# A gated attention and expert kernel: a new order of each attention step on all engines, and all low parts of expert weights subtracted by VectorE

**Profiler page.** One profiled execution on the slowest core, in us unless ns is written; L12 is line 12 of the kernel. 1 busy time (PEld: TensorE's weight loads), 2 busy tenths in 40 slices (PEclk: granted clock), 3 DMA queues, 4 the chain that ended last, 5 costly groups with the idle time before them and its releaser, 6 DMA issues. The chain is left out here.

```text
span 394.4 us, 6321 instructions
## 1 busy us (share of the span) xinstructions
PE 325.8 (83%) x1642; PEld 252.8 (64%) x1643; DVE 236.0 (60%) x686; ACT 137.5 (35%) x264; POOL 132.4 (34%) x149
## 2 busy tenths in 40 slices
PE   3977988798959899759908896988999999729997
PEld 3545566666747578558706585766787877628775
DVE  3176558576596366994593657754455556336673
ACT  3344554556433634621403143212322322202221
POOL 4230236325273143826300752572322332300000
PEclk9999898889995989965957999999999999959999
DMA  5790030300003031311101442474333334076971
GB/s 174 227 348 2 2 91 18 106 2 0 2 0 106 0 122 41 106 57 57 54 14 41 137 161 83 148 240 162 126 113 118 111 108 138 14 256 235 285 221 67
DMA packets 28815, 42.31 MB, mean 107 GB/s; under 512 B 3499, under 2 KB 23415, under 8 KB 28792
## 3 DMA queue, kind: packets, MB, share of 16 engines
q1 hardware_dynamic: 19712, 25.29, 21.1%
q0 software_dynamic: 4656, 12.66, 8.5%
q10 hardware_dynamic: 4424, 4.08, 3.0%
HBM read 26.21 MB, written 17.65 MB: 111 GB/s over the span
## 5 line engine op out<-in xcount | busy, mean ns | idle before, releaser
L1515 PE MATMUL ps<-w_parts,xs_hi 128*128 x312 | 97.2, 411 | 8.2 <-DVE xs_lo L1109 8.0
L1515 PEld LDWEIGHTS ps<-w_parts,xs_hi 128*128 128x128 f32 x312 | 54.8, 190 | 21.8 <-issue 13.4
L509 POOL TENSOR_TENSOR w_parts<-w_copy,w_parts 128x512 fp32r<-128x512 f32 x24 | 32.4, 1348 | 86.3 <-ACT w_copy L634 86.3
L1515 PE MATMUL ps<-w_parts,xs_lo 128*128 x156 | 48.9, 395 | 0.0
L721 ACT ACTIVATE xs_hi<-ps 128x256 fp32r<-128x256 f32 x39 | 14.9, 383 | 96.8 <-PE ps L1505 88.5
L823 DVE TENSOR_REDUCE row_max<-ps 128x8 f32<-128x512 f32 x32 | 22.0, 686 | 43.1 <-PE ps L1347 40.0
L517 POOL DMA_INDIRECT routed_x<-xm,place_id x32 | 32.8, 1024 | 19.4 <-DVE place_id L928 10.2
L1109 DVE TENSOR_TENSOR xs_lo<-ps,xs_hi 128x256 fp32r<-128x256 f32 x39 | 16.5, 424 | 37.9 <-ACT xs_hi L721 37.9
L554 POOL DMA_INDIRECT routed_g<-k_wide,return_id x20 | 19.4, 972 | 53.7 <-DVE return_id L1127 52.5
L1374 PEld LDWEIGHTS ps<-v_blk,probs_t 128*128 128x128 f32 x256 | 35.0, 219 | 1.1 <-issue 1.1
L1374 PE MATMUL ps<-v_blk,probs_t 128*128 128x34 f32 x256 | 35.0, 297 | 0.3 <-ACT probs_t L651 0.3
(11 more groups left out here) (206 smaller groups left out, 555.1 us busy)
## 6 DMA issues: line engine op xcount, KB each, us to landing
w_rows<-routed_g SPq DMA_DIRECT2D x16, 512.0 KB, 4.7
w_rows<-in_L_ffn_W SPq DMA_DIRECT2D x7, 1024.0 KB, 5.3
bo_wide<-routed_x SPq DMA_DIRECT2D x20, 130.0 KB, 2.0
v_blk<-routed_x SPq DMA_DIRECT2D x19, 130.0 KB, 2.1
x_all<-in_x SPq DMA_DIRECT2D x4, 512.0 KB, 7.7
out<-qo_t ACTq DMA_DIRECT2D x16, 128.0 KB, 3.7
routed_x<-w_rows ACTq DMA_DIRECT2D x8, 130.0 KB
setup_rows<-in_L_ffn_W SPq DMA_DIRECT2D x1, 1024.0 KB, 5.4
```

Source lines behind the costliest of these rows:

```text
L509: nc.gpsimd.tensor_tensor(w1_lo[:, e, m, cols], w1_copy[:, k % 2], w1_hi[:, e, m, cols].bitcast(F32), ALU.subtract).then_inc(w1_lo_ready, 1)
L1515: last = nc.tensor.matmul(bank, xpart[:, s, d], wpart[:, bass.ds(e, 1), d, w].rearrange("p o n -> p (o n)"), start=(k == 0 and d == 0), st ...
```

**Old kernel.**

| | before |
| --- | --- |
| time, median of 3 (lowest to highest) | 393.96 us (391.39 to 397.31) |
| time of the profiled execution | 396.17 us |
| span of the profiled execution | 394.4 us |
| TensorE matmul busy | 325.8 us (83%) |
| VectorE busy | 236.0 us (60%) |
| ScalarE busy | 137.5 us (35%) |
| GpSimd busy | 132.4 us (34%) |
| from 30 to 190 us (the attention steps): TensorE, VectorE, ScalarE, GpSimd busy | 135.76, 107.41, 71.19, 64.84 us |
| the same 160 us: mean granted TensorE clock | 0.86 |
| from 220 to 330 us (inside the expert tiles): TensorE, VectorE busy | 101.14, 63.24 us |
| the same 110 us: mean granted TensorE clock | 1.00 |

**Computes.**

```python
# x: 2 x 1024 x 256, ctx: 2 x 64 x 256; D = 256, 16 heads of 16, 8 experts, 2 per token, H = 512, all float32
Q, K, V = layernorm(x) @ Wq.T + bq, ctx @ Wk.T + bk, ctx @ Wv.T + bv        # split into 16 heads
attn = softmax(where(causal, Q @ K.T / sqrt(16), -inf))                     # row s of 1024 sees keys 0..min(s, 63)
x = x + tanh(g_xattn[0]) * ((attn @ V) @ Wo.T + bo)
n = layernorm(x)
gate = softmax(n @ Wg.T)
val, idx = top_k(gate, 2)
val = val / (val.sum(-1) + 1e-9)
for e in range(8):                                                         # only the two chosen experts count
    a, b = split(n @ W1[e].T + b1[e], 2)                                   # 512 and 512
    y = y + ((a * sigmoid(b)) @ Wo2.T + bo2) * comb[..., e:e + 1]
return x + tanh(g_ffn[0]) * y
```

**Modification.** Every engine's list of work inside an attention step is put in a new order. VectorE's scaling of a tile's attention output (`weigh`) moves from the next step into the tile's own step, and so do the residuals. All 24 early low parts are subtracted by VectorE straight from PSUM bank 5; ScalarE's copies to SBUF and GpSimd's subtractions are gone, and bank 5 is free again only when VectorE has subtracted (`w1_lo_ready` in place of `w1_copied`). The three tables `W1_HEAD`, `W1_MIDDLE` and `W1_END` say in which step and at which place each group is turned. Two `power` calls of GpSimd and two `moments` move. Behind the steps VectorE computes the first routing table before the late low parts and not after them, and `route(2)` moves into the first expert tile. In the expert tiles TensorE turns the tokens of the next tile ahead of both halves of a product and no longer between them, and the register load of the expert's number follows that.

```diff
 GROUPS = 4
 
 EARLY_GROUPS = (EXPERTS - 2) * 4
-W1_FIRST = {(0, 2): 1, (0, 3): 3, (1, 0): 5, (1, 1): 7, (1, 2): 9, (1, 3): 11, (2, 0): 13, (2, 1): 15, (2, 2): 17, (2, 3): 19,
-            (3, 0): 20, (3, 1): 22}
-W1_SECOND = {(0, 1): 0, (0, 2): 2, (0, 3): 4, (1, 0): 6, (1, 1): 8, (1, 2): 10, (1, 3): 12, (2, 0): 14, (2, 1): 16, (2, 2): 18,
-             (3, 0): 21, (3, 1): 23}
-FOLDS = {(0, 0): 0, (0, 2): 1, (1, 0): 2, (1, 2): 3, (2, 0): 4, (2, 3): 5, (3, 2): 6, (3, 3): 7}
+
+W1_HEAD = {(0, 3): 3, (1, 3): 11, (3, 1): 21}
+W1_MIDDLE = {(0, 1): 0, (0, 2): 2, (0, 3): 4, (1, 0): 6, (1, 1): 8, (1, 2): 10, (1, 3): 12, (2, 0): 13, (2, 1): 15, (2, 2): 17,
+             (2, 3): 18, (3, 0): 19, (3, 1): 22}
+W1_END = {(0, 1): 1, (0, 3): 5, (1, 0): 7, (1, 1): 9, (2, 0): 14, (2, 1): 16, (3, 0): 20, (3, 1): 23}
+FOLDS = {(0, 0): 0, (0, 1): 1, (0, 2): 2, (1, 2): 3, (1, 3): 4, (2, 3): 5, (3, 2): 6, (3, 3): 7}
 
 W1_BUFFER = (0, 1, 2, 0, 1, 0, 1, 0)
 W1_TURN = (0, 0, 0, 1, 1, 2, 2, 3)
 W1_AFTER = {3: 4, 4: 8, 5: 16, 6: 20, 7: 24}
 FOLD_STEPS = 2
 
-SCATTER_AFTER = {0: (2, 0, 2), 1: (2, 2, 4), 2: (2, 4, 6), 3: (2, 6, 8),
-                 8: (3, 0, 2), 9: (3, 2, 4), 10: (3, 4, 6), 11: (3, 6, 8)}
-RANKS_2, HEADS_3, ROUTER_3, RANKS_3 = 0, 3, 4, 8
-PLACES_2, MOMENTS_3, NORM_3, LOGITS_3, TOP_3, ROUTE_3, PLACES_3 = 0, 1, 2, 5, 6, 7, 8
-TABLE_2, TABLE_3 = (3, 4, 5), (9, 10, 11)
-PADS_AFTER = 11
+SCATTER_AFTER = {1: (2, 0, 2), 2: (2, 2, 4), 3: (2, 4, 6), 4: (2, 6, 8),
+                 7: (3, 0, 2), 8: (3, 2, 4), 9: (3, 4, 6), 10: (3, 6, 8)}
+RANKS_2, HEADS_3, ROUTER_3, RANKS_3 = 1, 3, 4, 7
+ROUTE_2, PLACES_2, MOMENTS_3, NORM_3, LOGITS_3, TOP_3, ROUTE_3, PLACES_3 = 0, 1, 2, 3, 5, 5, 6, 7
+TABLE_2, TABLE_3 = (3, 4, 5), (8, 9, 10)
+PADS_AFTER = 9
 ALL_GROUPS = EXPERTS * GROUPS
...
@@ -502,13 +502,6 @@
                 xc = x_all[:, c * CT:(c + 1) * CT]
                 nc.gpsimd.tensor_tensor(xc, xc, bo_b.unsqueeze(1).to_broadcast([P, CT, D]), ALU.add).then_inc(xb_ready, 1)
 
-            def w1_rest(k):
-
-                pool.wait_ge(w1_copied, k + 1)
-                e, m, cols = k // GROUPS, k % GROUPS // 2, slice(k % 2 * 512, k % 2 * 512 + 512)
-                nc.gpsimd.tensor_tensor(w1_lo[:, e, m, cols], w1_copy[:, k % 2], w1_hi[:, e, m, cols].bitcast(F32),
-                                        ALU.subtract).then_inc(w1_lo_ready, 1)
-
             def scatter(c, first, end):
 
...
 
             for c, i in STEPS:
-                if (c, i) in W1_FIRST:
-                    w1_rest(W1_FIRST[c, i])
                 if (c, i) in ((0, 3), (1, 2), (2, 0), (3, 1)):
                     add_bias(((0, 3), (1, 2), (2, 0), (3, 1)).index((c, i)))
                 if i == 1 and alive(c - 1):
                     power(CHUNKS + c - 1)
+                if (c, i) == (1, 1):
+                    power(3)
                 if (c, i) in ((2, 3), (3, 0)):
                     scatter(0, 4 * (c - 2), 4 * (c - 2) + 4)
                 if (c, i) == (3, 3):
                     scatter(1, 0, 8)
-                if (c, i) in W1_SECOND:
-                    w1_rest(W1_SECOND[c, i])
-                if i == 3 and 2 <= c + 2 < CHUNKS:
-                    power(c + 2)
+                if (c, i) == (0, 3):
+                    power(2)
 
             pool.wait_ge(w1_turned, ALL_GROUPS)
...
@@ -627,11 +618,6 @@
                 act.wait_ge(w1_turned, k + 1)
                 e, m, cols = k // GROUPS, k % GROUPS // 2, slice(k % 2 * 512, k % 2 * 512 + 512)
                 nc.scalar.activation(w1_hi[:, e, m, cols], ps[:, bank], ACT.Copy).then_inc(w1_hi_ready, 1)
-                if k < EARLY_GROUPS:
-                    if k > 1:
-
-                        act.wait_ge(w1_lo_ready, k - 1)
-                    nc.scalar.activation(w1_copy[:, k % 2], ps[:, bank], ACT.Copy).then_inc(w1_copied, 1)
 
             def queries(c, m):
                 act.wait_ge(q_done, c * KD + m + 1)
@@ -678,30 +664,34 @@
             for c, i in STEPS:
                 t = c * CT + i
                 evacuate(t)
-                if t + 1 < TILES:
-                    exps(2 * t + 2)
                 if i == 1 and alive(c + 1):
                     head_input(c + 1, 0)
-                if i == 2 and alive(c + 1):
-                    queries(c + 1, 0)
                 if i == 3 and alive(c - 1):
                     ffn_input(c - 1, 1)
                 if t + 1 < TILES:
-                    exps(2 * t + 3)
+                    exps(2 * t + 2)
+                if (c, i) in W1_HEAD:
+                    w1_part(W1_HEAD[c, i], 5)
+                if i == 1 and (c, i) in W1_MIDDLE:
+                    w1_part(W1_MIDDLE[c, i], 5)
+                if i == 2 and alive(c + 1):
+                    queries(c + 1, 0)
                 if i == 0 and alive(c - 2):
                     router_exp(c - 2)
                 if t > 0:
                     attn_out(t - 1)
-                if (c, i) in W1_FIRST:
-                    w1_part(W1_FIRST[c, i], 5)
+                if t + 1 < TILES:
+                    exps(2 * t + 3)
+                if i != 1 and (c, i) in W1_MIDDLE:
+                    w1_part(W1_MIDDLE[c, i], 5)
                 if i == 1 and alive(c + 1):
                     head_input(c + 1, 1)
+                if i == 2 and alive(c - 1):
+                    ffn_input(c - 1, 0)
                 if i == 2 and alive(c + 1):
                     queries(c + 1, 1)
-                if i == 2 and alive(c - 1):
-                    ffn_input(c - 1, 0)
-                if (c, i) in W1_SECOND:
-                    w1_part(W1_SECOND[c, i], 5)
+                if (c, i) in W1_END:
+                    w1_part(W1_END[c, i], 5)
 
             def late_parts(n):
                 for k in late_groups(n):
...
 
+            def early_rest(k):
+
+                dve.wait_ge(w1_hi_ready, k + 1)
+                e, m, cols = k // GROUPS, k % GROUPS // 2, slice(k % 2 * 512, k % 2 * 512 + 512)
+                nc.vector.tensor_tensor(w1_lo[:, e, m, cols], ps[:, 5], w1_hi[:, e, m, cols].bitcast(F32),
+                                        ALU.subtract).then_inc(w1_lo_ready, 1)
+
             for c, i in STEPS:
                 t = c * CT + i
                 if t + 1 < TILES:
                     shift(2 * t + 2)
-                if t > 0:
-                    weigh(t - 1)
-                if i == 0 and alive(c - 1):
-                    residual(c - 1, 0)
-                    if alive(c - 2):
-                        shift_logits(c - 2)
-                if i == 1 and alive(c - 1):
-                    residual(c - 1, 1)
-                if i == 3 and alive(c - 2):
-                    read_ranks(c - 2)
-                    places(c - 2)
+                if (c, i) in W1_HEAD:
+                    early_rest(W1_HEAD[c, i])
+                if i == 0 and alive(c - 2):
+                    shift_logits(c - 2)
                 if t + 1 < TILES:
                     shift(2 * t + 3)
+                if i == 1 and (c, i) in W1_MIDDLE:
+                    early_rest(W1_MIDDLE[c, i])
                 if i == 0:
                     if alive(c + 1):
 
@@ -1069,17 +1058,29 @@
                         normalise(c + 1, xn[:], xn_ready)
                     if alive(c - 2):
                         route_top(c - 2)
-                if i == 1:
-                    if alive(c - 1):
-                        dve.wait_ge(res_ready, c * 2)
-                        moments(CHUNKS + c - 1)
-                    if alive(c - 2):
-                        route(c - 2)
-                if i == 2:
-                    if alive(c - 1):
-                        ffn_norm(c - 1)
-                if i == 3 and alive(c + 2):
-                    moments(c + 2)
+                if i == 1 and alive(c - 1):
+                    moments(CHUNKS + c - 1)
+                if i == 2 and alive(c - 1):
+                    ffn_norm(c - 1)
+                if i == 3 and alive(c - 2):
+                    read_ranks(c - 2)
+                    places(c - 2)
+                weigh(t)
+                if i != 1 and (c, i) in W1_MIDDLE:
+                    early_rest(W1_MIDDLE[c, i])
+                if i == 0 and alive(c - 1):
+                    residual(c - 1, 1)
+                    dve.wait_ge(res_ready, c * 2)
+                if i == 3:
+                    residual(c, 0)
+                if i == 1 and alive(c - 2):
+                    route(c - 2)
+                if (c, i) == (0, 3):
+                    moments(2)
+                if (c, i) == (1, 1):
+                    moments(3)
+                if (c, i) in W1_END:
+                    early_rest(W1_END[c, i])
                 if (c, i) in FOLDS:
                     if (c, i) == (0, 0):
                         dve.wait_ge(setup_ready, 10)
...
@@ -1089,18 +1090,15 @@
                 for k in late_groups(n):
                     late_rest(k)
 
-            weigh(TILES - 1)
-            residual(3, 0)
+            for part in range(3):
+                table(0, part)
             late_rests(0)
```

(87 more changed lines are left out.)

**Outcome.** The kernel now needs 4.3% less time.

The kernel after takes 376.65 us (median of four runs, 375.01 to 379.63) beside 395.47 us (391.39 to 397.31) for the kernel before in the same comparison: a ratio of 0.957, with a 95% interval of 0.945 to 0.969. In some executions of a kernel the granted clock is lower and the time 1 to 2% longer; medians and ranges hold all executions, ratios leave these out, so a ratio can differ a little from that of the medians. The profiled executions differ by 394.4 - 373.6 = 20.8 us of span.

The account below looks back on a forecast made before the run. The prediction took TensorE to bound all three places changed, held up in them by VectorE's order of work. Savings of 8 + 6 + 5 = 19 us off 394 gave 375 us, with a range of 363 to 388 us.

Parts of the forecast that it names:

- three terms: Savings forecast in three places: attention steps 8 us, ahead of the expert tiles 6 us, expert tiles 5 us.
- Attention steps, forecast 8 us less: Attention steps: 9 us of gaps and 7 us of half-clock work saved, 8 us charged for new waits.
- two gaps of TensorE: Attention steps: TensorE waited 4.02 and 4.85 us for VectorE's residual and scaling; both should go, 9 us.
- half-clock work: Attention steps: TensorE's work at half clock that should go with the two gaps, estimated at 7 us.
- the charge of 8 us: Attention steps: new waits because bank 5 is held until VectorE comes round to its 24 added subtractions, 8 us.
- With the scaling inside its own step both gaps should go.: Attention steps: scaling in its own step removes TensorE's waits for VectorE's residual and scaling, 9 us.
- the forecast's way to a slower kernel: Attention steps: 24 groups each stall TensorE about 1 us on bank 5, clock falls, 399 us; chance of slower 0.06.
- Ahead of the expert tiles, forecast 6 us less: TensorE's 10.44 us standstill there shrinks by 6 us with the table first and the route inside the tiles.
- Expert tiles, forecast 5 us less: Expert tiles: tokens' low parts, turned half a tile earlier, are ready in time; of 8.0 us waits, 5 us less.

**Why the forecast of the time held, and which of its steps did not.**

The forecast was 375 us, and 376.65 us was measured, but two of its three terms were wrong, one of them in sign, and they cancelled. That the time came out so close is luck.

- **The main cause.** The gain comes from the new order of the lists of all engines taken together. With that order and the low parts still subtracted by GpSimd, the kernel took 374.32 us and its attention steps 139.98 us, beside 140.17 us with the whole change and 164.43 us before. With the old order kept and only the low parts moved to VectorE it took 412.42 us.
- **Attention steps, forecast 8 us less, measured 24.3 us less.** The forecast named two gaps of TensorE (4.02 and 4.85 us) and the half-clock work behind them, and held 8 us against them for a PSUM bank held longer. Term by term: 9 us of idle time were forecast and 12.0 us measured, 7 us of half-clock work and 12.3 us, and the charge of 8 us did not show. The forecast overlooked a wait on the other side: VectorE stood still for 43.1 us ahead of the row maximum, where TensorE computed the scores last in each step, behind weight turns that share one bank. In each step TensorE waited for VectorE at one place and VectorE for TensorE at another. With all lists rearranged, VectorE's wait for scores is 6.2 us, TensorE's idle time is down by 12.0 us, and its 756 matmuls take 12.3 us less at a granted clock of 0.95 in place of 0.87.
- **"With the scaling inside its own step both gaps should go."** The forecast let VectorE's scaling, moved into the tile's own step, close TensorE's gaps and shorten the steps. The gaps went, but as a cause by itself this fell. Put alone into the kernel before, that move cut TensorE's waits ahead of the attention transposes from 14.0 to 0.6 us and yet made the kernel slower, 404.93 us, since VectorE then waited for the weighting (20.5 us, 3.9 us before) in place of the scores, and TensorE's idle time stayed (25.2 us, 24.6 us before). Within the new lists it is worth 7.1 us of steps (147.28 us without it). Moving the scores ahead of the weight turns is worth 9.8 us of steps there (382.93 us for the kernel without it, 6.3 us more) and nothing alone (393.87 us); both together in the old lists gave 399.81 us. What is left, the places of the weight turns, the folds, and ScalarE's second exponential, was not taken apart, and which of it the two need stays open.
- **The charge for the bank held longer.** The forecast charged 8 us of new waits because bank 5 is free again only when VectorE has subtracted. It was right in kind. TensorE still waits 7.7 us for early subtractions on the bank (4.7 us ahead of weight turns, 2.4 and 0.6 us ahead of queries and head inputs). But in the new order no net cost shows: the steps took as long with GpSimd's subtraction. In the old order the same transfer made the steps 12.6 us longer. That resembles the forecast's way to a slower kernel, 399 us, by stalls on bank 5 and a falling clock, and it ended higher, at 412 us.
- **Ahead of the expert tiles, forecast 6 us less, measured 3.6 us less.** The table stands first and the route is out of the way, but the late weight turns now wait 3.22 us, and a turn of tokens 1.11 us, for low parts that stand behind the table on VectorE.
- **Expert tiles, forecast 5 us less, measured 6.5 us more.** The wait for low parts of tokens did fall, from 8.0 to 3.3 us, yet TensorE's idle time went only from 8.9 to 9.2 us: 1.9 us of waiting for the token load and other short ones came in. The 6.5 us are clock, nearly all: TensorE was busy for 131.02 us in place of 124.86 us for the same work, at 0.95 in place of 0.99. The clock was below 1.00 only in the first 51 us of the tiles: 0.83 over 31 us and 0.91 over the next 20, where the kernel before had 0.95 and 1.00. With the tokens turned between the halves again, all else new, the tiles took 138.46 us and the kernel 375.48 us, so the early turn is neither the gain that was forecast nor the main part of the loss. The loss goes with the new lists behind the steps, and not with the steps: in the four other variants with these lists the tiles took 139.8 to 141.6 us, and in the four that kept the old ones 133.5 to 135.3 us. One part of them was read closer. In one tile, VectorE now does the last part of a table, the router's logits and the top two. TensorE's wait there is 3.11 us, and 3.30 us with the early turn undone; the longest such wait before was 1.91 us. Four products behind it take 1.91 us in place of 1.08 us. That the packing of VectorE's work made this gap was read from the trace, and not tried alone; the other waits of the first tiles (1.15 us for the token load, 1.39 us for a normalisation) have half-clock work behind them too, and which of them makes the loss stays open.

The timeline of the kernel after around that wait (start us, length us, then the instruction) shows VectorE at work, but for one wait of 0.29 us, all the way to the low part for which TensorE stands still:

```profile
214.97 0.19 DVE L850 TENSOR_REDUCE lmax<-ps 128x4 f32<-128x32 f32 x1
...
216.34 0.37 DVE L865 MAX8 top<-score 128x8 f32<-128x8 f32 x4
...
217.37 0.42 DVE L1107 TENSOR_TENSOR xs_lo<-ps,xs_hi 128x256 fp32r<-128x256 f32 x1
```

The timeline of TensorE over the same time shows the gap, and the half clock behind it:

```profile
212.63 1.08 PE L1522 MATMUL ps<-w_parts,xs_hi 128*128 x4
...
217.95 0.72 PE L1522 MATMUL ps<-w_parts,xs_hi 128*128 x2 [3.11 <-DVE xs_lo L1107]
...
218.99 1.91 PE L1522 MATMUL ps<-w_parts,xs_hi 128*128 x4
```

The clock's share in all this was told too small in the forecast, 7 us of the steps where 12.3 us were measured. Before, the clock was 1.00 up to 115 us; behind the 4.02 us gap at 117.52 us the weighting took 3.47 us in place of 1.87 us, and the granted clock from 117 to 125 us was 0.50, the lower of its two levels, 1.2 GHz. In the kernel after, behind the 3.11 us gap, the clock was 0.50 from 220 to 222 us. The Trainium skill, "TensorE: Matmul & The Clock Gate", part 1, gives 1.2 GHz as the clock of an idle or cold array and 2.4 GHz as that of a busy one. Both traces agree: what is lost in such a gap is partly lost a second time behind it. Not every gap has this price: behind the 1.91 us wait inside the tiles of the kernel before, at 240 us, the clock stayed at 1.00.

**What to carry to other kernels.**

When two in-order engines wait for each other at different places of a step, moving one item in one list may only move the wait. Here the scores moved alone gave nothing and the scaling moved alone cost 10 us of the kernel, while within the full rearrangement they were worth 10 and 7 us of steps. So read the idle time on both engines, and judge a new order as a whole. A transfer of work between engines should be tried in the order that was made for it: the same 24 subtractions on VectorE cost 12.6 us of steps in the old lists and nothing that shows in the new ones.

**What the runs showed of the hardware.**

GpSimd's elementwise work and VectorE's stretch each other. In the kernel before, two timelines over the same microseconds:

```profile
120.68 1.26 POOL L509 TENSOR_TENSOR w_parts<-w_copy,w_parts 128x512 fp32r<-128x512 f32 x1 [4.72 <-ACT w_copy L634]
```

```profile
120.80 1.29 DVE L890 TENSOR_TENSOR pick<-expert_ids,top_idf 128x32 f32<-128x32 f32 x2
```

And the same pair in the kernel after, with GpSimd still:

```profile
186.85 0.29 DVE L880 TENSOR_TENSOR pick<-expert_ids,top_idf 128x32 f32<-128x32 f32 x2
```

Two selections of 128x32 took 1.29 us beside a GpSimd subtraction that ended within 0.2 us of them; the same pair takes 0.29 us when GpSimd is still. It goes both ways: GpSimd's subtraction, 1.27 us as a rule, took 2.63 us where a fold of VectorE ran beside its start, in the kernel before:

```profile
65.88 2.63 POOL L509 TENSOR_TENSOR w_parts<-w_copy,w_parts 128x512 fp32r<-128x512 f32 x1 [2.68 <-ACT w_copy L634]
```

```profile
65.11 2.28 DVE L1029 TENSOR_TENSOR setup_rows<-setup_rows 128x2040 f32<-128x2040 f32 x1
```

Over the steps of the kernel before, the copies of 128x8 had a mean of 738 ns beside 176 ns after, and the selections 1242 beside 188 ns. The Trainium skill, "GPSIMD Engine Reference", key points, says that the two engines share SBUF interfaces and contend when a VectorE instruction has two SBUF inputs or runs in a mode that uses both ports. The trace agrees for the selections, which have two such inputs, and the subtraction that reads one input from PSUM is the other side of it: 688 ns with and without GpSimd's idle work beside it. The copies and the normalisation below have one input each; in which mode they ran no trace shows. The stretching isn't gone in the kernel after either, where GpSimd still adds a bias; one normalisation of four tiles met it and took 3.50 us in place of 1.37 us:

```profile
76.79 4.67 POOL L503 TENSOR_TENSOR x_all<-x_all,bo_wide 128x1024 f32<-128x1024 f32 x2
```

```profile
79.09 3.50 DVE L805 TENSOR_SCALAR xm<-x_all,meanvar,rstd 128x256 f32<-128x256 f32 x4
```

That fits with who subtracts making no difference in the new order. VectorE was busy for 107.79 us of the steps with GpSimd subtracting and for 114.02 us without, so the 16.5 us of subtractions added only 6.2 us to VectorE. GpSimd's work beside a VectorE that subtracts too is paid on both engines: with the 24 idle subtractions on GpSimd the steps grew by 13.8 us, of which stretched instructions are a part, VectorE being busy for 5.7 us more, and the wait for a later bias another.
